# Eight tiles for two experts' gelus, both up projections in one block, and B and C stored ahead of the experts' weights

**Trace summary.** The page is one execution under the profiler, slowest core; times in us unless marked ns, Lnnn a source line. Parts: engine busy times, 40 slices in busy tenths (PEclk is TensorE's granted clock), DMA queues, the critical chain, the costliest instruction groups (busy, mean ns, idle before and its releaser), DMA issues. The chain is left out here.

```text
span 808.5 us, 7622 instructions
## 1 busy us (share of the span) xinstructions
PE 608.1 (75%) x2128; PEld 390.9 (48%) x2128; DVE 578.0 (71%) x990; ACT 537.6 (66%) x962; POOL 475.8 (59%) x338
## 2 busy tenths in 40 slices
PE   7646385787777877878778866866788776979998
PEld 4323142344444444444444433432565666878897
DVE  2348889788798689689889789992442455338986
ACT  2266366766867767767967765543866858586675
POOL 0069987967777857777877768624232333543333
PEclk9768577997998899899999797785889988989999
DMA  5062613503501620530630630130100000000000
GB/s 146 0 250 94 226 38 144 210 3 121 207 38 59 227 82 30 213 124 0 244 124 0 236 133 0 53 114 9 53 0 10 13 1 8 10 21 11 9 13 20
DMA packets 17608, 66.58 MB, mean 82 GB/s; under 512 B 2822, under 2 KB 6430, under 8 KB 17502
## 3 DMA queue, kind: packets, MB, share of 16 engines
q1 hardware_dynamic: 17278, 65.87, 23.1%
q10 hardware_dynamic: 288, 0.23, 0.1%
HBM read 62.38 MB, written 2.18 MB: 80 GB/s over the span
## 5 line engine op out<-in xcount | busy, mean ns | idle before, releaser
L1082 DVE TENSOR_TENSOR_SCAN psum<-psum,scan_area 128x371 f32<-128x371 f32 x256 | 223.8, 919 | 42.0 <-POOL scan_area L684 19.4
L696 POOL TENSOR_TENSOR scan_area<-carried,b_area 128x1484 f32<-128x1484 f32 x63 | 193.3, 3072 | 58.0 <-DVE psum L1082 57.8
L835 ACT ACTIVATE psum<-carried,neg_a 128x371 f32<-128x371 f32 x256 | 135.0, 564 | 59.0 <-DVE scan_area L1064 58.7
L1064 DVE TENSOR_TENSOR scan_area<-psum,c_area 128x742 f32<-128x742 f32 x128 | 118.5, 926 | 21.4 <-PE psum L1391 19.8
L705 POOL TENSOR_TENSOR scan_area<-scan_area 128x742 f32<-128x742 f32 x64 | 96.1, 1502 | 52.9 <-DVE scan_area L1064 52.9
L1256 DVE TENSOR_TENSOR hid_g<-hid,psum 128x742 f32<-128x742 f32 x64 | 59.3, 927 | 87.6 <-ACT hid L950 50.4
L1533 PE MATMUL psum<-x_parts,weights_hi 128*128 128x372 f32 x256 | 88.6, 382 | 7.2 <-ACT gates_hl L938 4.3
L950 ACT ACTIVATE hid<-psum,vecs 128x371 f32<-128x371 f32 x128 | 66.1, 568 | 39.1 <-PE psum L1533 38.7
L1391 PE MATMUL psum<-scan_area,ident 128*128 128x371 f32 x128 | 61.5, 567 | 25.1 <-POOL scan_area L707 25.0
L1443 PE MATMUL psum<-xn,expert 128*128 128x371 f32 x128 | 55.5, 536 | 25.9 <-ACT hid L879 11.5
L707 POOL TENSOR_TENSOR scan_area<-scan_area 128x371 f32<-128x371 f32 x64 | 62.3, 973 | 5.0
(11 more groups left out here) (225 smaller groups left out, 1247.9 us busy)
## 6 DMA issues: line engine op xcount, KB each, us to landing
b_area<-b_dram SPq DMA_DIRECT2D x32, 742.0 KB, 5.7
c_area<-c_dram SPq DMA_DIRECT2D x32, 742.0 KB, 4.4
expert<-moe SPq DMA_DIRECT2D x16, 514.5 KB, 4.0
weights_raw<-moe_w SPq DMA_DIRECT2D x4, 512.0 KB, 5.8
x_area<-xn SPq DMA_DIRECT2D x8, 185.5 KB, 6.0
out<-out_sb SPq DMA_DIRECT2D x8, 185.5 KB, 1.9
x_area<-x_t SPq DMA_DIRECT2D x1, 562.5 KB, 6.1
x_area<-x_t SPq DMA_DIRECT2D x1, 561.0 KB, 8.2
```

Of the source, the lines that this page charges most:

```text
L696: pool.tensor_tensor(drive[g % 2], dtu[i][:, half:half + 1, :].to_broadcast([P, GROUP, T]), b_rows[:, GROUP * states:GROUP * (states + 1), ...
L835: act.activation(ring[u % 2][:, k, 0:T], dt[i][:, half, :], ACT.Exp, scale=neg_a[:, at:at + 1])\
L1064: dve.tensor_tensor(read[u // 2 % 2][:, UNIT * (u % 2):UNIT * (u % 2 + 1), :], ring[u % 2][:, :, 0:T], c_rows[:, UNIT * states:UNIT * (sta ...
L1082: ins = dve.tensor_tensor_scan(h, h, drive[u // 2 % 2][:, UNIT * (u % 2) + k, :], 0.0, ALU.mult, ALU.add)
```

**Timings so far.**

| | before |
|---|---|
| median of 3 runs | 807.53 us |
| profiled execution, its own time | 810.27 us |
| span of the profile | 808.5 us |
| busy: PE / DVE / ACT / POOL | 608.1 / 578.0 / 537.6 / 475.8 us |
| mean granted clock of TensorE | 0.867 of full speed |
| scans of the eight batches | about 76 to 530 us, some 65 us a turn |
| turns 8 and 9, without scan | about 560 to 700 us |

**Task.**

```python
h = tok(x)
h = h + ssm(_layernorm(h))            # 256 channels x 16 states, recurrence over the tokens
h = h + ffn0(_layernorm(h))           # the part that is changed:
#   logits = x.mean(axis=1) @ gate_w + gate_b ; top_v, top_i = top_k(logits, 2)
#   for each chosen ex:  h = gelu(x @ w1[ex] + b1[ex]) ; out += (h @ w2[ex] + b2[ex]) * weight
#   (w1: 128 -> 512, four tiles of 128; w2: 512 -> 128)
h = h + attn(_layernorm(h))           # no heads, 371 x 371 scores
h = h + ffn1(_layernorm(h))           # all 8 experts, each with its top 92 tokens of a batch
```

**Modification.**

- `hid0` gets eight tiles in place of four, so that the gelus of the second expert need not wait for the first one's down projection. PE makes all eight up tiles, then both down projections; ACT does eight gelus and then one load of the exp/ln table. The second down projection goes to f_bank.
- SyncE issues a batch's stores of B and C ahead of its load of the experts' weights, and issues the first expert's load before it reads the second index.
- All tables of places are set anew.

```diff
...
         b2_mix = sb("b2_mix", [P, 2])
         xn2 = sb("xn2", [P, T])
         h2 = [sb(f"h2_{i}", [P, T]) for i in range(2)]
-        hid0 = sb("hid0", [P, H0T, T])
+        hid0 = sb("hid0", [P, 2 * H0T, T])
 
 
         a_centered = sb("a_centered", [P, T])
...
         y_gated_ready = signal("y_gated_ready", 2, head=3)
 
 
-        A_OUT, A_MEAN, A_VAR, A_GATE, A_WCOL, A_UP, A_DOWN, NA = 0, 1, 2, 3, 4, (5, 10), (9, 14), 15
+        A_OUT, A_MEAN, A_VAR, A_GATE, A_WCOL, A_UP, A_DOWN, NA = 0, 1, 2, 3, 4, (5, 9), (13, 14), 15
         a_mm = signal("a_mm", NA)
-        A_ON_F = (A_UP[0] + 1, A_UP[0] + 3, A_UP[1], A_UP[1] + 2)
+        A_ON_F = (A_UP[0] + 1, A_UP[0] + 3, A_UP[1] + 1, A_UP[1] + 3, A_DOWN[1])
         a_read = [signal("a_read_a", NA - len(A_ON_F), head=1), signal("a_read_f", len(A_ON_F), head=1)]
         a_squared = signal("a_squared")
         a_ln_ready = signal("a_ln_ready")
...
             eng.sem_inc(s.sem, s.head)
 
         SLOTS = 2 * NU
-        DRIVE_AT = (23, 0, 4, 7, 7, 11, 14, 21)
-        PAIRS_AT = (5, 7, 11, 12, 12, 22, 29, 34)
-        SUM_AT = (10, 17, 20, 23, 28, 29, 35, 38)
-        GATED_AT = (21, 36)
-        PAIRS_END_AT = (5, 7, 11, 12, 12, 22, 29, 32)
-        SUM_END_AT = (10, 17, 20, 23, 28, 29, 30, 32)
-        GATED_END_AT = (21, 32)
-        FRONT_AT = dict(mean=2, center=0, square=0, var=5, rs=1, norm=2, xi0=6, xi1=8, silu=8, z0=11, z1=0, silu1=4,
-                        silu_z=1, bc=14, bc_copy=12, dt0=17, abs0=13, dt1=21, abs1=18, soft=0, dtu=16)
-        EXPERTS_AT = dict(out=12, h1=10, mean=9, center=11, square=11, var=17, rs=13, norm=14, gate=21, top=15,
-                          exp=15, pair=18, wcol=23, weigh=21, mix=23, up0=(9, 28, 0, 13), gelu0=(8, 11, 0, 10),
-                          down0=7, add0=26, up1=(18, 11, 9, 14), gelu1=(26, 16, 10, 16), down1=29, add1=30)
-        ATTENTION_AT = dict(mean3=5, center3=0, square3=0, var3=2, rs3=1, norm3=2, q=6, q_copy=2, k=6, k_copy=5, v=7,
-                            v_copy=8, low=9, lowest=0, score=(12, 16, 19), top=(10, 12, 14), exp=(10, 13, 14),
-                            scale=15, diag=12, turn=(22, 0, 2), turned=(9, 17, 18), attn=9, add=20, mean4=23,
-                            center4=21, square4=23, var4=28, rs4=26, norm4=27, router=29, top4=30, exp4=30, prob4=0,
-                            gates=31, gates_copy=14)
-        EXPERTS_END_AT = dict(out=10, h1=10, mean=11, center=11, square=12, var=13, rs=11, norm=14, gate=15, top=15,
-                              exp=16, pair=16, wcol=17, weigh=18, mix=20, up0=(20, 21, 22, 23),
-                              gelu0=(20, 21, 22, 23), down0=18, add0=25, up1=(25, 26, 27, 28), gelu1=(25, 26, 27, 28),
-                              down1=29, add1=30)
-        ATTENTION_END_AT = dict(mean3=2, center3=1, square3=2, var3=3, rs3=4, norm3=5, q=6, q_copy=6, k=7, k_copy=7,
-                                v=8, v_copy=9, low=10, lowest=9, score=(10, 12, 14), top=(10, 12, 14),
-                                exp=(11, 13, 15), scale=16, diag=16, turn=(17, 18, 19), turned=(17, 18, 19), attn=20,
-                                add=20, mean4=21, center4=21, square4=22, var4=23, rs4=24, norm4=25, router=28,
-                                top4=28, exp4=29, prob4=29, gates=30, gates_copy=30)
-        ATTENTION_LAST_AT = dict(mean3=0, center3=1, square3=2, var3=3, rs3=4, norm3=5, q=6, q_copy=6, k=7, k_copy=7,
-                                 v=8, v_copy=9, low=9, lowest=9, score=(10, 12, 14), top=(10, 12, 14),
-                                 exp=(11, 13, 15), scale=16, diag=16, turn=(17, 18, 19), turned=(17, 18, 19), attn=20,
-                                 add=20, mean4=21, center4=21, square4=22, var4=23, rs4=24, norm4=25, router=28,
-                                 top4=28, exp4=29, prob4=29, gates=30, gates_copy=30)
-        CHOICE_AT = (17, 14, 0, 24, 23, 28, 20, 22, 31, 0, 15, 24, 19)
-        PARTS8_AT = (9, 11, 13, 14, 15, 16, 18, 19, 20, 22, 24, 26, 28, 30)
-        PARTS9_AT = (0, 1, 5, 7, 8, 10, 11, 12, 13, 14, 16, 17, 18, 19, 21, 22, 23, 25, 26, 29)
-        SECOND_CHOICE_AT = (2, 3, 4, 5, 6, 7, 8, 9, 10, 11, 15, 13, 14)
+        DRIVE_AT = (27, 0, 5, 7, 8, 8, 14, 14)
+        PAIRS_AT = (4, 7, 8, 9, 13, 19, 32, 36)
+        SUM_AT = (9, 17, 21, 23, 26, 29, 36, 39)
+        GATED_AT = (20, 38)
+        PAIRS_END_AT = (7, 7, 8, 12, 13, 16, 25, 42)
+        SUM_END_AT = (11, 14, 21, 26, 27, 29, 31, 35)
+        GATED_END_AT = (20, 35)
+        FRONT_AT = dict(mean=0, center=0, square=0, var=5, rs=1, norm=2, xi0=7, xi1=7, silu=8, z0=11, z1=11, silu1=8,
+                        silu_z=8, bc=15, bc_copy=12, dt0=19, abs0=14, dt1=20, abs1=19, soft=19, dtu=20)
+        EXPERTS_AT = dict(out=12, h1=10, mean=14, center=11, square=11, var=18, rs=13, norm=14, gate=20, top=15,
+                          exp=16, pair=18, wcol=25, weigh=21, mix=23, up0=(27, 27, 28, 28), gelu0=(24, 25, 23, 23),
+                          down0=25, add0=28, up1=(25, 28, 28, 28), gelu1=(25, 25, 24, 25), down1=29, add1=30)
+        ATTENTION_AT = dict(mean3=0, center3=0, square3=0, var3=4, rs3=1, norm3=2, q=7, q_copy=2, k=4, k_copy=4, v=8,
+                            v_copy=8, low=8, lowest=8, score=(12, 16, 20), top=(10, 12, 14), exp=(9, 13, 15),
+                            scale=15, diag=15, turn=(21, 21, 21), turned=(15, 17, 14), attn=23, add=20, mean4=23,
+                            center4=21, square4=23, var4=27, rs4=29, norm4=29, router=30, top4=30, exp4=28, prob4=30,
+                            gates=30, gates_copy=30)
+        EXPERTS_END_AT = dict(out=3, h1=5, mean=8, center=6, square=8, var=12, rs=13, norm=10, gate=16, top=14,
+                              exp=16, pair=17, wcol=16, weigh=17, mix=18, up0=(18, 19, 20, 21),
+                              gelu0=(16, 19, 19, 22), down0=26, add0=26, up1=(22, 22, 25, 25), gelu1=(17, 22, 23, 25),
+                              down1=30, add1=30)
+        ATTENTION_END_AT = dict(mean3=2, center3=0, square3=6, var3=3, rs3=8, norm3=3, q=6, q_copy=8, k=12, k_copy=8,
+                                v=12, v_copy=8, low=25, lowest=13, score=(13, 16, 15), top=(3, 13, 12),
+                                exp=(16, 16, 16), scale=17, diag=17, turn=(17, 18, 19), turned=(18, 18, 19), attn=20,
+                                add=19, mean4=22, center4=24, square4=24, var4=26, rs4=26, norm4=25, router=30,
+                                top4=27, exp4=27, prob4=27, gates=31, gates_copy=26)
+        ATTENTION_LAST_AT = dict(mean3=0, center3=0, square3=0, var3=3, rs3=2, norm3=3, q=6, q_copy=5, k=7, k_copy=5,
+                                 v=7, v_copy=8, low=34, lowest=5, score=(9, 12, 15), top=(8, 11, 12),
+                                 exp=(10, 14, 14), scale=12, diag=15, turn=(16, 18, 19), turned=(16, 18, 19), attn=18,
+                                 add=19, mean4=21, center4=22, square4=23, var4=24, rs4=24, norm4=25, router=28,
+                                 top4=25, exp4=27, prob4=29, gates=30, gates_copy=30)
+        CHOICE_AT = (10, 20, 20, 20, 24, 25, 25, 25, 26, 27, 31, 29, 29)
+        PARTS8_AT = (10, 17, 17, 17, 17, 18, 18, 20, 22, 26, 26, 25, 31, 31)
+        PARTS9_AT = (0, 0, 4, 6, 8, 9, 10, 12, 15, 16, 16, 16, 16, 18, 20, 22, 23, 25, 25, 29)
+        SECOND_CHOICE_AT = (2, 2, 3, 5, 5, 5, 11, 13, 11, 13, 17, 22, 23)
         EARLY_RESULTS = 1
         CHOOSE_FROM = 34
         LONE_GATES = 20
...
             def load_experts(b):
 
                 sp.wait_ge(experts_known, 1)
-                chosen = [sp.value_load(top_i[0:1, j:j + 1], min_val=0, max_val=E - 1) for j in range(2)]
-
-                sp.sem_clear(experts_known)
-                for j, e in enumerate(chosen):
+                for j in range(2):
+                    e = sp.value_load(top_i[0:1, j:j + 1], min_val=0, max_val=E - 1)
+                    if j == 0:
+                        sp.sem_clear(experts_known)
                     sp.dma_start(expert[j][:, :], moe0[bass.ds(e, 1), :, :].rearrange("a p n -> p (a n)"))\
                       .then_inc(expert_loaded[j].sem, 16)
 
...
 
             def loads(n, i, before_last):
 
-                store_b(n, i)
                 for g in range(GROUPS):
                     load_b(n, i, g)
                     if g == GROUPS - 1:
                         before_last()
                     load_c(n, i, g)
 
+            store_b(0, 0)
             loads(0, 0, lambda: None)
+            store_b(1, 1)
             loads(1, 1, lambda: None)
+            store_b(2, 0)
             load_experts(0)
             loads(2, 0, lambda: None)
             for n in range(2, B - 1):
+                store_b(n + 1, 1 - n % 2)
                 load_experts(n - 1)
                 loads(n + 1, 1 - n % 2, lambda: keep_rest(n - 2))
 
...
                 for j in range(2):
                     for m in range(H0T):
                         yield places[f"gelu{j}"][m]
-                        if j and m == 0:
-
```

(13 more changed lines are left out.)

**Effect.**

| | before | after |
|---|---|---|
| median (4 runs each) | 808.4 us | 773.66 us (770.82 to 775.18) |
| profiled execution / its span | 810.27 / 808.5 us | 773.43 / 771.6 us |
| busy: PE / DVE / ACT / POOL | 608.1 / 578.0 / 537.6 / 475.8 us | 595.0 / 579.9 / 505.0 / 477.5 us |
| mean granted clock of TensorE | 0.867 | 0.885 |

A forecast was written before the change was run, and what follows sets the result against it. In scan turns the loop of decays (ACT), scans (DVE) and drives (POOL) was taken to set the time. Block 3, places 2 and table loads behind the scans 6 us: 807.5 - 3 - 2 - 6 = 796.5, predicted 797 us, range 782 to 810.

The forecast's parts named there:

- The eight gelus' block lasts 8.6 us and one wait of about 4 us takes the place of two: In scan turns, one block of eight gelus replaces two of four, 8.6 us for 10.7; DVE waits once, about 4 us.
- 3 us from the block and 2 us from the places in the scan turns: Scan turns: joined block saves at most 0.5 us a turn, 3 us over seven; new places save 2 us of POOL's waits.
- Some 8 loads go behind the scans, 10 us of ACT, of which 6 reach the end: From 560 to 700 us, last-layer and expert gelus share one table; some 8 loads go, saving 6 us at the end.
- The earlier stores and the split read of the index end no wait: SyncE's earlier stores and split index read were forecast to end no visible wait: 0 us.
- 2 us more of waiting in each scan turn: Long block starves the scans in seven turns, tail's gain lost behind PE: 821 us; chance of slower 0.12.

**Why the prediction was wrong.**

The direction was right (35 us faster, ratio 0.956), but 797 us was forecast, the range ended at 782, and 773.7 came.

**The main cause** is the order of work in turns 8 and 9, behind the scans, which the new tables of places set: 31.0 of the 36.9 us between the two traces lie there. With the places of these two turns put back in the new kernel 0.995 of the old time was left, and with them alone put into the old kernel, four tiles and all, it took 783.4 us, 0.964. Three things are in it:

- *Turn 8: two chains run side by side.* Two chains start when the scans are over: the attention of batch 6, and the experts of batch 7, whose first step is an out projection and the sum h1 behind it. Before, the out projection stood behind norm, q, k, v and the first score of the attention, and h1 came 15.7 us after the last step of the scans. After, it takes the first gap of that chain, and h1 comes 4.5 us after it. With only these two chains' places put back the kernel took 794.2 us, 20 us more, 18.3 of them in turn 8 and 10.3 of these ahead of h1. The last batch's experts release its attention, so what they gain passes on to the next turn.
- *Table loads.* With gelu left out in these turns, so that ACT loads no table there, the old kernel took 789.8 us in place of 811.2 beside it: 28 loads of 1.28 us cost 21 us of their 36. In the new order 17 are left, and leaving them out too gains 2 us by the medians and 3.5 by the ratios. The chain that ended last holds 18 of the old kernel's 28 loads and five of the new one's 17.
- *Turn 9.* Its places alone, put back in the new kernel on top of those of turn 8, took the turn from 72.5 to 80.9 us. Which of them do it was not told apart.

In turn 8 the first two nearly add up. From the end of the scans to the last add of batch 7's experts the old order took 85.7 us, 74.4 us without loads, and the new order 64.4 us with loads or without; the 10.0 us that stay lie ahead of h1. How the loads go matters, though: in the new kernel with the old places of the two chains, nine loads less in turn 8 (15 to 6) brought that last add 3.8 us forward and the end of the kernel not at all (794.2 and 791.9 us).

**Step by step.**

- *"The eight gelus' block lasts 8.6 us and one wait of about 4 us takes the place of two":* right in kind, and the wait was a little longer. The block lasts 8.5 us and DVE waits 5.05 us behind it in the turn that was read. All of DVE's waits for decays grew from 17.3 to 33.7 us.
- *"3 us from the block and 2 us from the places in the scan turns":* right in size in one trace, where the scans ended 4.6 us earlier, but partly by luck. The scan of the first batch ended 2 to 4 us later with the new places (112.4 to 113.5 us in place of 109.6 to 110.5), and the seven behind it took 428 to 433 us in place of 437 to 438. So these seven got 3 to 10 us shorter where 5 were forecast, and the first gave part of it back. Three kernels whose orders up to there are those of the new one, with only places behind the scans put back, ended the scans at 545.7 to 546.7 us, as before the change (546.3). Nearly all of their 4 to 5 us more lies in one turn, the third (68.7 us in place of 64.3), where the granted clock from 190 to 200 us was 0.50 to 0.55 in them and 0.83 in the new kernel; why it differed was not found out. The shares of the block and of the places were not told apart.
- *"Some 8 loads go behind the scans, 10 us of ACT, of which 6 reach the end":* this is the step that failed. It was all that was forecast for turns 8 and 9, and they lost 31.0 us. Eleven loads went, not eight. The share of 6 in 10 was that of the old order (21 us of 36), but it was taken for the loads that go alone. In the new order those that stay cost little too (4.5 us of 22), so 17.4 us came from loads (21.9 us in the two turns of the old kernel less 4.5 us in the new one). And there was no term at all for the order itself, which gives the other 13.6 us, found between the two kernels with no loads in either. The diff moves the out projection of the last batch from slot 10 to 3, and the trace before shows PE at half the clock and waiting ahead of it. That stretch, from 546 to 562 us, lay outside the window from 560 us on from which the term was read.
- *"The earlier stores and the split read of the index end no wait":* not tried by itself, so its share in the scan turns stays open.
- *The way to the slower side, "2 us more of waiting in each scan turn":* the longer waits of DVE are real (16.4 us more), yet POOL's before the drives fell by 34 us in the same stretch, and the scans ended no later.
- *The eight tiles* were priced in the scans only. Together with the new places of the scans and the earlier stores, but with the old places behind the scans, they left the kernel at 0.995. With the new places in turns 8 and 9, turn 8 took 71.1 us with eight tiles and 78.3 us with four. No run changed the tiles alone.

What the Trainium skill says in "ScalarE: Activation LUTs", section "Table sets: the hidden batching unit" ("Batch activation calls by set, not by function"), agrees with the old kernel, where taking the loads away gained 21 us. It doesn't decide alone: nine loads less gained nothing at the end where the two chains kept their old order.

**What to carry to other kernels.**

Where a software pipeline drains, look at which chain releases the next one and start its first step in the first gap of the other chain: ten microseconds lay in the two matmuls of one projection that stood one chain too late. Price the drain by itself, by windows cut at the same work, since an average over the kernel hides it, and let the window begin where the last stage ends. A table load costs time where it lies on the chain that ends last: here 28 loads cost 21 us in one order and 17 cost 2 to 4 us in the other. So count the loads on that chain, or measure them with a function of the resident table in their place, before taking loads away.

**What the runs showed of the hardware.**

TensorE's clock went with the order. In the stretch of turn 8 ahead of h1 in the old kernel, where PE was busy for 10.6 of 15.7 us in short pieces with waits of 0.6 to 2.3 us between them, the granted clock was 0.50 of full speed (1.2 of 2.4 GHz), and a pair of 128x371 matmuls took 1.60 us. In the new order it was low at first as well, then full for 5.5 us, where a pair took 0.79 to 0.89 us; it fell again after 6 us in which PE was busy for 2.0 (windows after, columns as above):

```profile
541.70:546.20 4.50, 3.87 (x7) 2.23 (x8) 1.07 (x4) 1.52 (x3) 3.96 (x13) 0.62 0.16 42
546.20:551.70 5.50, 4.51 (x16) 1.89 (x14) 1.95 (x4) 3.63 (x6) 4.23 (x7) 1.00 0.00 0
551.70:557.70 6.00, 1.98 (x6) 0.68 (x6) 3.90 (x18) 2.02 (x7) 0.00 (x0) 0.85 0.00 0
557.70:563.70 6.00, 5.14 (x21) 4.99 (x21) 1.39 (x7) 3.76 (x8) 0.00 (x0) 0.58 0.53 176
```

In all five traces with the old places of the two chains the granted clock stayed at 0.50 for 10 us behind the scans; in the three with the new ones it was 0.73 to 1.00 from 4.5 to 10 us. The mean over turn 8 rose from 0.82 to 0.90. The earlier h1 owes it little: with the new places in the old kernel h1 came 5.7 us behind the scans at a clock of 0.50 throughout, 10.0 us earlier than with the old places, and 11.2 us earlier is all that the new kernel has. The Trainium skill, "TensorE: Matmul & The Clock Gate", section "What's actually happening", has the same two levels and says that "the default state is throttled, and activity releases the throttle"; the trace after agrees, as the clock rose behind 4.5 us of which PE was busy for 3.9.

Gelu, ln and exp in turn cost three loads, not two. In the old kernel's turn 9 a norm behind a gelu shows one load before ln and another before exp, and a third before the next gelu:

```profile
641.55 1.28 ACT L892 ACT_TABLE_LOAD   x1
642.85 0.55 ACT L892 ACTIVATE psum<-psum,eps_col 128x371 f32<-128x371 f32 x1
643.41 1.28 ACT L894 ACT_TABLE_LOAD   x1
644.70 0.46 ACT L894 ACTIVATE psum<-psum 128x371 f32<-128x371 f32 x1
645.19 1.28 ACT L950 ACT_TABLE_LOAD   x1
```

The Trainium skill, "ScalarE: Activation LUTs", section "Table sets: the hidden batching unit", has one load for ln and then exp, as one set holds both. Here the automatic loads come once for each of the two, and the measurement decides. Where the kernel loads the exp/ln table by hand behind its gelus, as in the scan turns, the ln and the exp that follow show none (216.75 and 217.30 us in the timeline after). A switch costs 1.29 to 1.30 us of ACT in these rows, from the start of the load to the start of the function.
